# Three products per pair of heads with the rope's swapped rows by transfer, a down projection ordered by parts, and one group for the last four normalisations

## The edit

- For a pair of heads the products are K, R (rope rows of both heads) and N (content rows of both heads). The first four pairs have a fourth one, S, the swapped rope rows, whose matmuls are cut into four groups of 32 output rows; from the fifth pair on VectorE multiplies R by both tables, and four transfers exchange the neighbouring groups of 32 rows of the sine product, which GpSimd then subtracts.
- High and low parts of the queries are made in staging tiles (QN, QR) for both heads at once, and eight transfers per pair bring them to QQ, as keys were brought already. For the first groups the high parts are sent ahead of the low ones.
- The rope of the keys is computed for both halves of the rows at once, one half on partitions 0 to 63 and one on 64 to 127, ahead of the first attention step; the copies of swapped query weights by GpSimd are gone. The first operations of the kernel are put in another order, the scaling factors in two steps.
- All lists of step numbers are new.
- `down` goes part by part over its four row blocks, and waits for the low part only before the last four matmuls. The statistics, power, normalisation and addition of row blocks 4 to 7 are done in one group, with the normalisation shared by VectorE and ScalarE, the additions by GpSimd and VectorE, and two of the four stores on ScalarE's queue.

```diff
-        KINDS = "KABS"
...
+        KINDS = "KRN"
+        SWAPS = 4
...
+        EARLY = [("R", 2), ("S", 2), ("N", 2)]
+        FIRST_JOBS = [("K", 0), ("K", 1), ("R", 0), ("S", 0), ("R", 1), ("S", 1), ("N", 0), ("N", 1),
+                      ("K", 2), ("K", 3)] + EARLY
+        STEP_JOBS = [[] for t in range(4 * NQ)]
+        for j, t in enumerate(JOB_STEPS):
+            m, kind = j // 3, KINDS[j % 3]
+            if (kind, m) not in FIRST_JOBS:
+                STEP_JOBS[t].append((kind, m))
+                if kind == "R" and m < SWAPS:
+                    STEP_JOBS[t].append(("S", m))
+        JOB_ORDER = FIRST_JOBS + [j for jobs in STEP_JOBS for j in jobs]
+        def made(*j):
             return JOB_ORDER.index(j) + 1
-        def jobs_at(t):
-            return [j for j in LATER_JOBS if JOB_STEPS[j] == t]
...
+            def swap(m):
+                sp.wait_ge(s_rs, m + 1)
+                if m >= 2:
+                    sp.wait_ge(s_rot, m - 1)
+                if m >= SWAPS + 2:
+                    sp.wait_ge(ld_sw[m % 2], 64 * ((m - SWAPS) // 2))
+                for r in range(4):
+                    o = r ^ 1
+                    sp.dma_start(STG[32 * o:32 * o + 32, 4 + m % 2, :],
+                                 STG[32 * r:32 * r + 32, 2 + m % 2, :]).then_inc(ld_sw[m % 2], 16)
...
+            def query_rows(m, src, row, part, done):
...
-                    r = slice(64 - 64 * e, 128 - 64 * e)
...
-            load_codes(1)
-            sp.wait_ge(s_plo, 3)
...
+            def place_queries(m):
+                n, p = divmod(m, 2)
+                part = LO if m < SWAPS else BOTH
+                if m >= 2:
+                    sp.wait_ge(ld_q[p], 64 * n)
+                if n >= 3 and p == 0:
+                    sp.wait_ge(s_sc, 2 * (LAST[n - 3] + 1))
+                sp.wait_ge(s_nl, m + 1)
+                query_rows(m, QN, 64, part, ld_q[p])
+                sp.wait_ge(s_lo, m + 1)
+                query_rows(m, QR, 0, part, ld_q[p])
...
             def rotate(m):
-                n, p = divmod(m, 2)
-                a, b, w = (STG[:, 3 * (m % 2) + k, :] for k in range(3))
-                if m >= 2:
-                    pool.wait_ge(s_rs, 3 * (m + 1))
-                    pool.wait_ge(s_klo, m + 1)
-                    if dequantized[0]:
-                        pool.wait_ge(s_deq, dequantized[0])
-                    nc.gpsimd.tensor_tensor(a[0:64, :], a[0:64, :], w[0:64, :], ALU.add)\
-                        .then_inc(s_rot, 1)
-                    pool.wait_ge(s_rot, 2 * m - 3)
-                    nc.gpsimd.tensor_tensor(b[64:128, :], b[64:128, :], w[64:128, :], ALU.add)\
-                        .then_inc(s_rot, 1)
-                if m == 0:
-                    pool.wait_ge(s_rot3, 2)
+                a = STG[:, m % 2, :]
+                pool.wait_ge(ld_sw[m % 2], 64 * ((m - SWAPS) // 2 + 1))
+                pool.wait_ge(s_rc, m + 1)
+                nc.gpsimd.tensor_tensor(a, a, STG[:, 4 + m % 2, :], ALU.subtract).then_inc(s_rot, 1)
+            def query_low(m):
                 pool.wait_ge(s_qhi, m + 1)
-                for e in range(2):
...
+            def nope_high(m):
+                act.wait_ge(s_aux, made("N", m))
+                if m >= 2:
+                    act.wait_ge(ld_q[m % 2], 64 * (m // 2))
+                nc.scalar.activation(QN[:, m % 2, 0, :], bank(jobbank("N", m)), ACT.Copy,
+                                     scale=1.0 / WS).then_inc(s_nh, 1)
             def query_hi(m):
-                n, p = divmod(m, 2)
-                act.wait_ge(*((s_rot2, m + 1) if m < 2 else (s_rot, 2 * m - 2)))
-                if m < 2:
-                    act.wait_ge(s_rot3, m + 1)
-                if n >= 3 and p == 0:
-                    act.wait_ge(s_sc, 2 * (LAST[n - 3] + 1))
...
+            def key_rope(j):
+                for k in range(2):
+                    for hf in range(2):
+                        mm = nc.tensor.matmul(PS[64 * hf:64 * hf + 64, SETUP_BANKS[2 + j], :],
+                                              (KR2, KR2S)[j][:, k, :], xT[hf][:, k, :],
+                                              start=(k == 0), stop=(k == 1),
+                                              tile_position=(0, 64 * hf))
...
+            def qjob(kind, m):
+                n, p = divmod(m, 2)
+                g, hf = divmod(n, 2)
+                b = jobbank(kind, m)
+                if (kind, m) not in FIRST_BANKS:
+                    aux_free((kind, m))
+                if m == 4:
+                    pe.wait_ge(s_ulo, 2)
+                    pe.wait_ge(s_wlo, 5)
+                q, cols = 2 * g + p, slice(512 * hf, 512 * hf + 512)
+                x = [(CK if kind == "K" else XD)[:, s, cols] for s in range(2)]
+                w = [{"K": WUK, "N": WN, "R": WR, "S": WR}[kind][:, s, q, :] for s in range(2)]
+                if kind != "S":
+                    split_mm(bank(b), w, x).then_inc(s_aux, 1)
                 else:
-                    pe.wait_ge({"rope": s_rkf, "weights": s_wfr, "shift": s_mte, "unit": s_mx}[st],
-                               m + 1)
-            def rope(i):
-                aux_free(("rope", i))
-                for k in range(2):
-                    mm = nc.tensor.matmul(bank(aux_bank("rope", i)), (KR2S, KR2)[i][:, k, :],
-                                          xT[1][:, k, :],
-                                          start=(k == 0), stop=(k == 1))
-                mm.then_inc(s_rk, 1)
...
-            def qjob(j):
-                n, p, kind = j // 8, j % 8 // 4, KINDS[j % 4]
-                g, hf = divmod(n, 2)
-                o = bank(jobbank(j))
-                if j in LATER_JOBS:
-                    aux_free(("job", j))
-                if j == 16:
-                    pe.wait_ge(s_ulo, 4)
-                    pe.wait_ge(s_wlo, 8)
-                    pe.wait_ge(s_wsw, 16)
-                q, cols = 2 * g + p, slice(512 * hf, 512 * hf + 512)
-                if kind in "AB":
-                    w = [WQ[:, s, 2 * q + (kind == "B"), :] for s in range(2)]
-                else:
-                    w = [(WUK if kind == "K" else WSW)[:, s, q, :] for s in range(2)]
-                x = CK if kind == "K" else XD
-                split_mm(o, w, [x[:, s, cols] for s in range(2)]).then_inc(s_aux, 1)
...
             def down(k):
                 c, n = divmod(k, NT)
                 pe.wait_ge(m_hi, k + 1)
-                pe.wait_ge(m_lo, k + 1)
-                for a in range(4):
-                    o = PS[:, 4 + 2 * c + a // 2, 256 * (a % 2):256 * (a % 2) + 256]
-                    lh = [IH[:, k % 3, s, 128 * a:128 * a + 128] for s in range(2)]
-                    mm = split_mm(o, lh, [WD[s][:, n, :] for s in range(2)],
-                                  start=(n == 0 and a % 2 == 0), stop=(n == NT - 1), check=False)
+                for i in range(3):
+                    if i == 2:
+                        pe.wait_ge(m_lo, k + 1)
+                    for a in range(4):
+                        o = PS[:, 4 + 2 * c + a // 2, 256 * (a % 2):256 * (a % 2) + 256]
+                        lh = IH[:, k % 3, i // 2, 128 * a:128 * a + 128]
+                        mm = nc.tensor.matmul(o, lh, WD[i % 2][:, n, :],
+                                              start=(n == 0 and i == 0 and a % 2 == 0),
+                                              stop=(n == NT - 1 and i == 2), skip_group_check=True)
+                        if k == 2 * NT - 1 and i == 2 and a == 1:
+                            mm.then_inc(m_e, 1)
                 mm.then_inc(m_d, 1)
...
+            def turn(kind, m):
+                hf = m // 2 % 2
+                cols = slice(512 * hf, 512 * hf + 512)
+                dve.wait_ge(s_aux, made(kind, m))
+                if kind == "R":
+                    if m >= 2:
+                        dve.wait_ge(s_lo, m - 1)
+                    V_.tensor_tensor(STG[:, m % 2, :], bank(jobbank("R", m)), CA[:, cols], ALU.mult)\
+                        .then_inc(s_rc, 1)
+                if kind == "S" or m >= SWAPS:
+                    if m >= SWAPS + 2:
+                        dve.wait_ge(ld_sw[m % 2], 64 * ((m - SWAPS) // 2))
+                    V_.tensor_tensor(STG[:, (2 if m >= SWAPS else 4) + m % 2, :],
+                                     bank(jobbank(kind, m)), SS[:, cols], ALU.mult).then_inc(s_rs, 1)
+                if kind == "S":
+                    dve.wait_ge(s_rs, m + 1)
+                    V_.tensor_tensor(STG[:, m % 2, :], STG[:, m % 2, :], STG[:, 4 + m % 2, :],
+                                     ALU.add).then_inc(s_rot, 1)
+            def nope_low(m):
+                dve.wait_ge(s_nh, m + 1)
+                V_.scalar_tensor_tensor(out=QN[:, m % 2, 1, :], in0=bank(jobbank("N", m)),
+                                        scalar=1.0 / WS, in1=QN[:, m % 2, 0, :], op0=ALU.mult,
+                                        op1=ALU.subtract).then_inc(s_nl, 1)
...
-            def turn(j):
```

(164 more changed lines are left out.)

645 lines of the change are left out of this document (336 added, 309 removed), and 14 rows, old and new, of the table UNIT_STEPS.

## The computation

```python
def _L0_attn_ref(x, W_dkv, W_dq, W_kr, W_qc, W_qr, W_uk, W_uv, W_o):
    c_kv = x @ W_dkv                                             # 1024 x 128
    x_dq = x @ W_dq                                              # 1024 x 128
    k_rope = _apply_rope(x @ W_kr, cos, sin)                     # 64 wide, one for all 16 heads
    q_nope = jnp.einsum('bsk,hkc->bhsc', x_dq, W_qc)             # 64 per head
    q_rope = _apply_rope(jnp.einsum('bsk,hkr->bhsr', x_dq, W_qr), cos, sin)
    k_nope = jnp.einsum('bsk,hkc->bhsc', c_kv, W_uk)
    v = jnp.einsum('bsk,hkd->bhsd', c_kv, W_uv)                  # 16 per head
    score = jnp.einsum('bhsc,bhtc->bhst', q_nope, k_nope) + jnp.einsum('bhsr,btr->bhst', q_rope, k_rope)
    score = jnp.where(causal, score, -jnp.inf)
    attn = jax.nn.softmax(score / math.sqrt(d_h), axis=-1)
    out = jnp.einsum('bhst,bhtd->bhsd', attn, v)
    return out.transpose(0, 2, 1, 3).reshape(Bx, Sx, H * d_h) @ W_o

def _L0_ffn_ref(x, ...):                                          # weights 4-bit codes x scales of blocks of 32
    gate = jnp.einsum('th,nh->tn', xt, Wg)                       # 2048 wide
    up = jnp.einsum('th,nh->tn', xt, Wu)
    gelu = jnp.tanh(0.7978845608028654 * (gate + 0.044715 * gate ** 3)) * gate * 0.5 + gate * 0.5
    return jnp.einsum('tn,hn->th', gelu * up, Wd)

x = x + _layernorm(_L0_attn_ref(_layernorm(x), ...))              # x is 1 x 1024 x 256, float32
x = x + _layernorm(_L0_ffn_ref(_layernorm(x), ...))
```

## Where the time went without the edit

| | |
|---|---|
| median of 3 runs | 475.82 us (475.25 to 477.11) |
| profiled execution | 476.89 us, span of its trace 475.1 us |
| TensorE busy | 426.1 us (90%) |
| VectorE busy | 307.1 us (65%) |
| ScalarE busy | 227.7 us (48%) |
| GpSimd busy | 197.4 us (42%) |
| granted TensorE clock, mean | 0.978 |
| transfer of key rows into KK (128 KB), issue to landing | 2.4 us |

### Its profile

How to read it: one execution, slowest core, us unless ns; L and a number is a source line. 1 busy time by engine, 2 the same in 40 slices (tenths; PEclk the granted TensorE clock), 3 DMA queues, 4 the chain that set the end, 5 groups by cost and what they waited for, 6 DMA issues and landing times.

```text
span 475.1 us, 7577 instructions
## 1 busy us (share of the span) xinstructions
PE 426.1 (90%) x2810; PEld 222.1 (47%) x2810; DVE 307.1 (65%) x607; ACT 227.7 (48%) x352; POOL 197.4 (42%) x205
## 2 busy tenths in 40 slices
PE   0977797894989999999998999999999999999991
PEld 0533342331445434445344355555566666665561
DVE  5297549353698416885249899856577765576654
ACT  2555541543434565445655256645443455444440
POOL 3267573225451167241465523423134432244325
PEclk9998989997999999999999899999999999999998
DMA  9943050000110101000111111000000000000001
GB/s 213 207 102 81 12 128 23 1 22 1 29 39 4 43 22 24 22 23 2 46 23 36 32 44 46 24 1 0 1 2 0 1 1 1 1 11 12 22 1 45
DMA packets 27316, 16.09 MB, mean 34 GB/s; under 512 B 14096, under 2 KB 26128, under 8 KB 27280
## 3 DMA queue, kind: packets, MB, share of 16 engines
q1 hardware_dynamic: 22608, 14.29, 12.4%
q10 hardware_dynamic: 4672, 1.31, 1.5%
HBM read 8.26 MB, written 1.05 MB: 20 GB/s over the span
## 4 chain that ended last, share of the span: by engine, by line
PE 68%; DVE 20%; ACT 4%; issue 4%; POOL 2%; DMA 1%; POOLq 0%; SPq 0%; DVEq 0%; ACTq 0%
PE PS L862 16%; PE PS L864 15%; PE PS L866 15%; DVE MXB L1326 8%; PE PS L1038 6%; PE PS L972 4%; PE PS L1006 3%; ACT PT L753 2%; PE PS L943 2%; DVE RAW L1387 2%; DMA X<-in_L_attn_x_dram 1%; PE PS L1085 1%; DVE BITS L1391 1%; DVE STG L1318 1%; PE PS L891 1%
## 5 line engine op out<-in xcount | busy, mean ns | idle before, releaser
L753 ACT ACTIVATE PT<-PS,nrm 128x1024 f32<-128x1024 f32 (+3 forms) x96 | 86.3, 901 | 109.0 <-PE PS L1025 81.4
L1326 DVE TENSOR_REDUCE MXB<-PS 128x1 f32<-128x512 f32 (+3 forms) x152 | 91.4, 655 | 20.9 <-PE PS L978 11.5
L631 POOL TENSOR_TENSOR QQ<-PT,QQ 128x512 f16<-128x512 f32 x32 | 37.0, 1156 | 86.1 <-ACT QQ L853 86.1
L972 PE MATMUL PS<-KK,QQ 128*128 128x512 f16 (+3 forms) x192 | 53.1, 337 | 15.3 <-issue 6.2
L862 PE MATMUL PS<-QQ,KK 128*128 128x512 f16 (+3 forms) x192 | 63.7, 332 | 0.0
L864 PE MATMUL PS<-QQ,KK 128*128 128x512 f16 (+3 forms) x192 | 63.2, 329 | 0.0
L866 PE MATMUL PS<-QQ,KK 128*128 128x512 f16 (+3 forms) x192 | 63.0, 328 | 0.0
L544 POOL TENSOR_TENSOR QQ<-STG,QQ 128x512 f16<-128x512 f32 x32 | 36.3, 1157 | 33.5 <-ACT QQ L726 33.5
L839 ACT ACTIVATE PT<-PS,SM 128x512 f32<-128x512 f32 x32 | 22.0, 688 | 58.7 <-PE PS L866 58.7
L562 POOL TENSOR_TENSOR DQ<-RAW,SG 128x1024 f32<-128x1024 f16 x12 | 23.0, 1913 | 46.2 <-DVE RAW L1396 40.3
L1038 PE MATMUL PS<-PT,V 128*17 128x512 f32 (+3 forms) x384 | 41.7, 508 | 0.0
(11 more groups left out here) (192 smaller groups left out, 894.9 us busy)
## 6 DMA issues: line engine op xcount, KB each, us to landing
KK<-KST SPq DMA_DIRECT2D x32, 128.0 KB, 2.4
X<-in_L_attn_x_dram SPq DMA_DIRECT2D x2, 512.0 KB, 5.5
RAW<-L_ffn_gate_W_packed_dram SPq DMA_DIRECT2D x4, 256.0 KB, 3.6
KK<-KR SPq DMA_DIRECT2D x8, 128.0 KB, 2.4
KK<-KR SPq DMA_DIRECT2D x4, 256.0 KB, 4.2
RAW<-n_L_ffn_up_W_packed_dram SPq DMA_DIRECT2D x4, 256.0 KB, 2.9
RAW<-L_ffn_down_W_packed_dram SPq DMA_DIRECT2D x4, 256.0 KB, 2.7
out_dram<-X SPq DMA_DIRECT2D x8, 128.0 KB, 1.7
```

What stands on the lines that cost most here:

```text
L631: nc.gpsimd.tensor_tensor(IH[:, k % 3, 1, :], itr[:, k % 2, :], IH[:, k % 3, 0, :], ALU.subtract).then_inc(m_lo, 1)
L753: nc.scalar.activation(PT[:, k % 2, 2 * p:2 * p + 2, 0:w], PS[:, 2 * p:2 * p + 2, 0:w], ACT.Exp, scale=ESC).then_inc(s_ex, 1)
L972: mm = nc.tensor.matmul(PS[:, b, w * i:w * i + w], QQ[:, n % 3, h0 + i, 0, 128 * s:128 * s + 128], KK[:, g % 2, h0 + i, 0, k0:k1], start=( ...
L1326: V_.tensor_reduce(MXB[:, n % 2, part, s, h0:h0 + nh], bank(aux_bank("unit", u), nh * (k1 - k0)).rearrange("p (h t) -> p h t", h=nh), AX.X ...
```

## Measured

The edit saved 5.2% of the run time.

The kernel after takes 450.55 us (450.39 to 452.1, 4 runs) against 475.53 us (475.21 to 477.11, 4 runs) of the kernel before on the same chip: a ratio of 0.9476, with a 95% interval of 0.9446 to 0.9506. Its profiled execution has a span of 448.5 us; TensorE is busy 411.8 us (426.1 before), VectorE 300.5 (307.1), GpSimd 147.5 (197.4), and the mean granted clock is 0.988 (0.978).

The account below looks back on a forecast made before the run. TensorE was taken to bound the kernel between 60 and 355 us, where most of the change acts. 475.8 - 7.7 - 1.8 - 3 - 2 = 461.3 us, with about 2 us for bubbles 463 us, range 454 to 472.

Parts of the forecast that it names:

- The direction: Whole kernel: faster by over 0.5% at chance 0.88, within 0.5% at 0.04, slower at 0.08.
- the largest term: Head pairs from the fifth on: one of four products goes, 7.7 us of TensorE.
- TensorE bounds the whole stretch from 60 to 355 us: Between 60 and 355 us TensorE, busy 276.23 of 295.00 us, was taken as the bound.
- the shorter making of the queries on GpSimd: Query making: GpSimd loses a half rotation per pair, transfers add about 2.4 us; several steps of slack, small loss counted.
- One product fewer for twelve pairs: Pairs from the fifth on: 36 matmuls of 512 columns go, 7.7 us of TensorE, nearly all in the bound stretch.
- The swapped product of the first four pairs: First four pairs: twelve matmuls of 32 rows, four at a time in column groups, not costing more than before.
- The rope of the second half of the keys: First attention steps: four matmuls, 1.79 us, and two VectorE passes behind them leave; 1.8 us gained.
- The start: Kernel start: GpSimd's half-height additions of 1.79 us before the first maxima go, transfers take part back; some 3 us shorter.
- The end: Kernel end: three rounds of power and addition become one, eight of twelve last matmuls run before the low part; 2 us.
- Two us lost to waits for the new transfers: Allowance on the summed forecast: about 2 us lost to bubbles, raising 461.3 to 463 us.
- The forecast way to be slower: Swap and placement in one ordered queue: eight groups each wait about 3 us, 24 against 14 gained, 486 us; slower 0.08.

## Afterwards

### Why the prediction was wrong on the size

The direction was right, and so was the size of the largest term; the size of the whole was 25.0 us instead of 12.8, and outside the range of 454 to 472 us.

- **The main cause has two parts of about 8 us each, and only one was forecast.** One is TensorE time: putting the fourth product per pair back in the kernel after costs 8.1 us (458.63 against 450.55 us). The other is the moment of the row maxima, the work of VectorE ahead of each group's exponentials: putting only the 27 row maxima of the second group back to their old, late steps costs 8.2 us (458.71 us). Both together cost 14.8 us of the 25.0 (13.4 by the ratios to the kernel before).
- **The step that failed: that TensorE bounds the whole stretch from 60 to 355 us, and that the shorter making of the queries on GpSimd, having several steps of slack, gains nothing.** TensorE's busy share of 94% is an average. In the first group of the kernel before, from 47.7 to 87.0 us, it is busy 32.1 of 39.3 us. GpSimd first makes weight parts and copies for later groups until 61.7 us, then the additions for the next group's queries; the first product for a maximum of that group starts only at 67.2 us, and VectorE is then busy 9.69 of the last 10.60 us of the group. This was the other part of the result: with early queries and early maxima the first group fell from 39.3 to 29.7 us, and with the maxima alone made late again it took 37.4 us. New step lists without the shorter query path do not give this: the kernel before with them took 486.18 us, its first group 41.5 us, with TensorE waiting 9.2 us for queries. What in the shorter path does it is not shown: the order of GpSimd's work, the additions taken from it, the copies left out and the earlier products were changed at once, and no run only moves the weight parts behind the additions in the kernel before.
- **One product fewer for twelve pairs, forecast as 36 matmuls of 0.215 us, 7.7 us.** The size held: 8.1 us with the product back. It was put back as twelve 32-row matmuls, 0.76 us of TensorE in the chain each time, so its own price would be 9.1 us at most. That the sum comes so near is in part luck. The three products that stand in the second group, where TensorE is busy 42.35 of 48.30 us, cost nothing; those of the fourth to sixth group cost 4.7 us, since TensorE is busy 58.6 of 59.1 us in the fifth and sixth; and 1.6 us of the trace lie in a stretch at a lower clock ahead of any of them.
- **The swapped product of the first four pairs, forecast not to cost more as twelve matmuls of 32 rows.** It takes 0.76 us in the chain against 0.65 for three full matmuls, so this step missed by 0.1 us a pair.
- **The rope of the second half of the keys, forecast 1.8 us.** With that rope left out of the kernel before, the time stayed the same (475.74 against 475.9 us, ratio 0.9981 to 1.0014): TensorE then waited 2.8 us for GpSimd's weight copies in the next block. The term is zero there, since the same GpSimd chain ends hardly earlier (75.0 against 75.4 us). In the kernel after, where the copies are gone, it was not measured.
- **The start, forecast 3 us.** The first scores come at 44.8 us in place of 47.7. This held in size; no run tells which of the changes at the start gave it.
- **The end, forecast 2 us.** From the last low part to the end it is 8.6 us in place of 10.0, 1.4 us. The eight matmuls taken out of the wait gave 1.2 us; the statistics, now all behind the last matmul, took 0.4 us more; and from the power on only 0.6 us were saved, since one power over four columns takes 1.04 us against 0.55 us for one.
- **Two us lost to waits for the new transfers.** The kernel after shows less: TensorE's waits for a query transfer add up to 0.2 us. They are not always so small: in the kernel with the old decoding steps, whose first group does the same work, one of them is 1.5 us. The query rows go in eight transfers of 64 KB for each of the first four pairs and in four of 128 KB for each later pair (not in eight for every pair); the former land 2.0 us after issue, the latter 2.3 us. The Trainium skill, DMA: Bandwidth & Descriptors, section Anatomy of one DMA, gives about 2.0 us as a fixed cost that does not grow with size (it speaks there of transfers issued by GpSimd; these come from the sync queue). By that rule the trace agrees for these two: twice the bytes cost 0.3 us more. It does not for the 256 KB transfers of the keys' rope rows, which took 4.4 us.
- **The forecast way to be slower, one transfer queue in order that makes each of eight groups wait about 3 us,** did not come: TensorE waits for no transfer longer than 0.2 us in the attention part of the kernel after.

What stays open: 10 to 12 us of the 25.0 are in neither part. With the fourth product and the late maxima both put back, the traces still place 2.9 us at the start, 1.3 us behind the last scores, 5.6 us in the second group, which takes 49.0 us against 54.6 before, and about 2 us in the last four groups. It isn't the steps of the weight decoding (451.47 us with the old ones). GpSimd's work in the second group fell from 25.1 to 15.3 us, which may be the same cause as in the first group, but no run isolates it. Single traces of the same work differ by up to 2.4 us in one group (29.7 against 32.1 us for the first), so the smaller of these numbers are rough.

### What to carry to other kernels

Before a stretch is called bound by one engine, cut it at the program's own stages and look at each: an engine that is 94% busy over 295 us left 7 of 39 us idle in the one stage where its inputs were late. An engine with a low busy share can still set the pace through the moment at which its chain ends, so when a change shortens such a chain, ask what starts earlier and whether the next engine was idle until then. Step lists and structure have to be judged together: early steps for the maxima were worth 8 us with the short chain, and all the new lists with the long chain cost 10 us. Look also at what stands ahead of the urgent work in an engine's program: 8.5 us of the chain were for later groups. And when the parts of a forecast add up well, check in the trace that each is paid where it was forecast.

### What the runs showed of the hardware

- Twelve matmuls of 32 output rows and 512 columns, four side by side in column groups, take 0.76 us in the chain of the kernel after, where three full ones take 0.65. The Trainium skill, TensorEngine Tiling (Array Packing), Theoretical Speedup, gives up to four times for dimensions of at most 32. The trace agrees nearly: by an estimate from 0.215 us each they would take 2.6 us one after another, 3.4 times as long.
- TensorE ran at half its clock (1.2 instead of 2.4 GHz) for short stretches. In the kernel before, it stood idle for 2.7 us until 58.45 us, and the matmuls behind that follow one another at 0.43 us instead of 0.215:

```profile
59.06 0.43 PE PS L864
59.48 0.43 PE PS L866
```

  The mean granted clock of the first stretch and of the first three blocks rose from 0.96 and 0.94 to 1.00 in the kernel after; the second group has 0.94 before and 0.93 after. It also differs between executions: the first block of scores, with the same work in the kernel after, in the one with the old decoding steps and in the one with the fourth product back, had 1.00, 0.96 and 0.89 and took 13.6, 15.1 and 15.2 us. The Trainium skill, TensorE: Matmul & The Clock Gate, section "Wait — 56ns, not 53.3ns?", gives 426.7 ns from start to start for 512 columns at the low clock and 215.7 ns at the high one; the rows agree.
- GpSimd's maximum across partitions (L620 before, L691 after) has a record of 0.38 us, but GpSimd records nothing for some 6 us ahead of it and 7.4 to 7.7 us behind it, in both kernels (the rows of the kernel before):

```profile
103.17 0.38 POOL L620 PARTITION_ALL_REDUCE gx<-gx  x1 [5.76 <-issue]
111.28 1.25 POOL L535 TENSOR_TENSOR STG<-STG 64x512 f32<-64x512 f32 x1 [7.72 <-issue]
```

  TensorE's longest wait after the first scores lies just behind it, 6.2 us before and 5.5 us after. Where it stood at an earlier step behind a long GpSimd chain, VectorE waited 18.6 us for it and TensorE 9.5 us. No run took it out, so its price is not measured.
